# Weight loading and turning moved inside the tower's program; a rearranged pixel load; one projection one tile later

## The diff under test

1. There is no `prepare` block. The tower's program has a `start` on each engine. PE turns the 6 token groups, then runs `tok` of pair 0 with each contraction piece as soon as its weights and pixels are there, then turns the 10 matrix groups, then `turn_h`. The 8 pattern groups are turned in the first pair, where the even `f` tiles would stand. The banks are those of the FFN.
2. The raw token weights and matrices lie in a tile `shared`, whose bytes are also k, v, gate and work. `patch` has one half only, and the `b` steps stand after `tok` in the list.
3. A pixel DMA takes whole patch rows: per partition 4 image rows in one run of 896 words instead of two runs of 448. It takes 16 patch rows, 2 of them from before the image's channel, so all 32 partitions of a quarter are filled and `pad` goes. For the very first channel of the first image the two rows come from elsewhere, in a DMA of their own. The token weights are loaded in runs of 96 words, in an order that fits.
4. SP loads the token weights, half of pair 0's pixels, the patterns, then pair 1. ACT loads the other half of pair 0, the five matrices and the biases.
5. In the list, `o1` and `o2` stand earlier, `b0` to `b2` between `tok` and `turn_g`, and `wo` after `f9` instead of `f8`.

```diff
 class Pixels:
+    BEFORE = 2
     def __init__(self, nc, ctx, s, x):
+        self.x = x.rearrange("n c (r g i) w -> (n c r) g (i w)", g=4, i=4)
...
-    def load(self, sp, p, j, c):
-        s, slot = self.s, self.slot(j, c)
-        for n in range(PAIR):
-            at = p * PAIR + n
-            img = self.x[at:at + 1] if isinstance(p, int) else self.x[bass.ds(at, 1)]
-            rows = img[:, c].rearrange("n (r h g i) w -> g r (n h) (i w)", h=2, g=4, i=2)
-            for g in range(4):
-                first = g * self.QUARTER + n * s.rows
-                sp.dma_start(self.raw[first:first + s.rows, slot].rearrange("r h i w j -> r h (i w j)"),
-                             rows[g]).then_inc(self.raw_in[slot], 16)
+    def load(self, eng, p, j, c, n):
+        s, slot, rows = self.s, self.slot(j, c), self.QUARTER // PAIR
+        first = ((p * PAIR + n) * s.chans + c) * s.rows - self.BEFORE
         for g in range(4):
+            at = g * self.QUARTER + n * rows
+            into = self.raw[at:at + rows, slot].rearrange("r h i w j -> r (h i w j)")
+            if isinstance(first, int) and first < 0:
+                eng.dma_start(into[0:-first], self.x[0:-first, g]).then_inc(self.pad_in, 16)
+                eng.dma_start(into[-first:], self.x[0:first + rows, g]).then_inc(self.raw_in[slot], 16)
+            else:
+                where = slice(first, first + rows) if isinstance(first, int) else bass.ds(first, rows)
+                eng.dma_start(into, self.x[where, g]).then_inc(self.raw_in[slot], 16)
...
-        patch = [sb(f"patch_{n}", [P, 2, s.ksubs, T2], F32R) for n in ("hi", "lo")]
+        patch = [sb(f"patch_{n}", [P, s.ksubs, T2], F32R) for n in ("hi", "lo")]
...
-            "kvu0 kvu1 q f0 kvu2 o0 kvu3 f1 kvu4 b0 kvu5 f2 kv b1 f3 f4 heads tok f5 o1 f6 f7 turn_g b2 "
-            "f8 b3 wo f9 o2 f10 b4 norm turn_h f11 f12 b5 f13 f14 turn_x f15 keep").split()]
+            "kvu0 kvu1 q f0 kvu2 o0 kvu3 f1 kvu4 o1 kvu5 f2 kv o2 f3 f4 heads tok f5 b0 f6 b1 f7 b2 turn_g "
+            "f8 b3 f9 wo b4 f10 norm turn_h f11 b5 f12 f13 f14 turn_x f15 keep").split()]
...
             for what, n in ORDER:
+                if what == "f" and not before and n % 2 == 0 and "pat" in steps:
+                    steps["pat"](PAT_GROUPS[n // 2])
...
+            if "start" in steps:
+                steps["start"]()
+            for what, n in ORDER:
+                if what in "ob" and what in steps:
+                    steps[what](1, 1, n)
             run_pair(steps, 0, 0, before=False)
...
         @block.tensor
         def _(pe):
+            def start():
+                pe.wait_ge(consts, 5)
+                for n in TOK_GROUPS:
+                    turn_weights(n)
+                tok(0, 0)
+                for n in MAT_GROUPS:
+                    turn_weights(n)
+                turn_h(0, 0)
...
         @block.scalar
         def _(act):
+            def start():
+                for c in range(CHANS):
+                    loaded_pixels.load(act, 0, 0, c, 1)
+                for m in range(5):
+                    act.dma_start(mat_nat[:, m], mats[m].rearrange("(e p) d -> p e d", p=P)).then_inc(mats_in[m], 16)
...
+                for c in range(CHANS):
+                    for ks in (2 * c, 2 * c + 1):
+                        weights_high(ks)
+                    for ks in (2 * c, 2 * c + 1):
+                        split_pixels(0, 0, ks)
+                act.wait_ge(bias_made, 1)
+                tok(0, 0)
+                for n in MAT_GROUPS:
+                    weights_high(n)
+                copy_h(0, 0)
...
             def split_pixels(p, j, ks):
                 act.wait_ge(pixels_turned, CHANS * p + ks // 2 + 1)
                 if ks == 0:
-                    since(act, tok_done, 2 * p - 2)
+                    since(act, tok_done, 2 * p)
```

More of the change, by code:

```diff
@@ L102, in __init__ @@
         self.pad_in = ctx.enter_context(nc.semaphore("pad_in"))
-        assert PAIR * s.rows <= self.QUARTER and s.patch == 4 * P // self.QUARTER
+        assert PAIR * (s.rows + self.BEFORE) == self.QUARTER and s.patch == 4 * P // self.QUARTER
     def slot(self, j, c):
         return j * self.s.chans + c
[L108 to L113, removed]
-        for g in range(4):
-            at = g * self.QUARTER + used
-            eng.dma_start(self.raw[at:at + spare].rearrange("p s h i w j -> p (s h i w j)"), some).then_inc(self.pad_in, 16)
@@ L131, in prepare @@
[L131 to L240, removed]
-                    pe.wait_ge(pat_in, 16)
-                elif m < 4:
-                    pe.wait_ge(centred, m + 1)
-                else:
-                    pe.wait_ge(mats_in[m], 16)
-                if n >= 4:
-                    pe.wait_ge(low, n - 3)
-                for e, piece in enumerate(src):
-                    last = pe.transpose(banks[n % 4][:, e * P:(e + 1) * P], piece, w.ident[:])
-                last.then_inc(turned, 1)
@@ L371, in run_all @@
         def run_all(eng, steps):
-            for j in range(2):
-                for what, n in ORDER:
-                    if what in "ob" and what in steps:
-                        steps[what](j, j, n)
-                if j == 0:
-                    for what in ("tok", "turn_h"):
-                        if what in steps:
-                            steps[what](0, 0)
+            if "start" in steps:
[3 more added lines that the diff above has]
+                    steps[what](1, 1, n)
             run_pair(steps, 0, 0, before=False)
@@ L408, in load @@
                     sp.wait_ge(pixels_turned, CHANS * (p - 2) + c + 1)
-                    loaded_pixels.load(sp, p, j, c)
+                    for n in range(PAIR):
+                        loaded_pixels.load(sp, p, j, c, n)
             def store(i, j):
@@ L434, in _, with turn_weights @@
         def _(pe):
+            def turn_weights(n):
+                kind, src, _ = groups[n]
+                m = (n - s.ksubs) // s.halves
+                if kind == "tok":
+                    pe.wait_ge(tok_in, 16 * 2 * s.halves)
+                elif kind == "pat":
+                    pe.wait_ge(pat_in, 16)
+                elif m < 4:
+                    pe.wait_ge(centred, m + 1)
+                else:
+                    pe.wait_ge(mats_in[m], 16)
+                if n >= FFN_BANKS:
+                    pe.wait_ge(wt_low, n + 1 - FFN_BANKS)
+                for e, piece in enumerate(src):
+                    last = pe.transpose(fb[n % FFN_BANKS][:, e * P:(e + 1) * P], piece, w.ident[:])
+                last.then_inc(wt_turned, 1)
+            def start():
[6 more added lines that the diff above has]
+                turn_h(0, 0)
             def tok(i, j):
                 p = 2 * i + j
-                pe.wait_ge(patch_low, s.ksubs * (p + 1))
+                first = isinstance(p, int) and p == 0
+                if not first:
+                    pe.wait_ge(patch_low, s.ksubs * (p + 1))
                 for m in range(s.halves):
@@ L444, in tok @@
                     for ks in range(s.ksubs):
+                        if first and m == 0:
+                            pe.wait_ge(wt_low, ks + 1)
+                            pe.wait_ge(patch_low, ks + 1)
                         for a, b in passes(*w.tok, *patch):
-                            last = pe.matmul(gb[TOK[m]][:, 0:T2], a[:, ks, m * P:(m + 1) * P], b[:, j, ks],
+                            last = pe.matmul(gb[TOK[m]][:, 0:T2], a[:, ks, m * P:(m + 1) * P], b[:, ks],
                                              start=n == 0, stop=n == 3 * s.ksubs - 1)
```

125 lines of the change are left out of this document (110 added, 15 removed).

## The program it belongs to

```python
h = patches(x, 16) @ tok_W.T + tok_b + position        # 64 x 196 tokens x 256
n = layernorm(h)
q, k = relu(n @ Wq.T) / 4, relu(n @ Wk.T) / 4          # 16 heads of 16
v, u = n @ Wv.T, silu(n @ Wu.T)
h = h + (srms_norm(q @ (k.T @ v)) * u) @ Wo.T          # linear attention, per head
acts = gelu(layernorm(h) @ input_patterns.T).mean(1)   # 64 x 2048
# route: top 256 of 2048 -> process weights -> top 128 of 1024, softmax -> values
#        -> output weights -> top 256 of 2048 -> one vector of 256 per image
out = h + vector[:, None, :]
```

## Baseline

| | us |
|---|---|
| median of 3 runs (1791.88 to 1796.01) | 1794.66 |
| the profiled execution | 1792.7 |
| its span, first to last instruction | 1790.7 |
| first kvu matmul of pair 0 / of pair 1 | 86.26 / 128.65 |

### Its profile

One profiled execution on the slowest core, in us unless ns is written; L12 is line 12 of the kernel. 1 busy time (PEld: TensorE's weight loads), 2 busy tenths in 40 slices (PEclk: granted clock), 3 DMA queues, 4 the chain that ended last, 5 costly groups with the idle time before them and its releaser, 6 DMA issues. The chain is left out here.

```text
span 1790.7 us, 32340 instructions
## 1 busy us (share of the span) xinstructions
PE 1523.7 (85%) x10035; PEld 1461.8 (82%) x10035; DVE 1026.3 (57%) x2479; ACT 879.0 (49%) x3121; POOL 107.8 (6%) x240
## 2 busy tenths in 40 slices
PE   1479999999999999999999999999999996572133
PEld 1369999999999999999999999999999996431122
DVE  2365555555555555555555555555555443736776
ACT  1235555555555555555555555555555545511320
POOL 0010000000000000000000000000000000000000
PEclk8699999999999999999999999999999998585567
DMA  5211111111111111111111111111100002485008
GB/s 99 82 54 43 41 39 36 36 36 37 37 37 37 37 37 37 37 36 36 36 36 36 36 36 36 36 37 37 37 24 9 10 13 77 142 203 142 0 22 266
DMA packets 80357, 94.19 MB, mean 53 GB/s; under 512 B 12977, under 2 KB 78513, under 8 KB 79281
## 3 DMA queue, kind: packets, MB, share of 16 engines
q1 hardware_dynamic: 79744, 93.40, 18.8%
q10 hardware_dynamic: 576, 0.35, 0.2%
HBM read 68.01 MB, written 25.69 MB: 52 GB/s over the span
## 5 line engine op out<-in xcount | busy, mean ns | idle before, releaser
L641 ACT ACTIVATE ffn<-ffn 128x196 f32<-128x196 f32 x1024 | 332.7, 325 | 254.4 <-PE ffn L557 253.9
L557 PE MATMUL ffn<-x_t_hi,pat_w_hi 128*128 128x392 f32 x1024 | 362.0, 353 | 1.7 <-DVE x_t_lo L765 1.7
L557 PE MATMUL ffn<-x_t_lo,pat_w_hi 128*128 128x392 f32 x1024 | 350.1, 342 | 0.0
L557 PE MATMUL ffn<-x_t_hi,pat_w_lo 128*128 128x392 f32 x1024 | 348.7, 340 | 0.0
L490 PE MATMUL gen<-qkvu_w_hi,h_t_hi 128*98 128x256 f32 x768 | 216.2, 282 | 5.4 <-ACT q_t L599 5.1
L490 PE MATMUL gen<-qkvu_w_hi,h_t_lo 128*98 128x256 f32 x768 | 216.2, 282 | 0.0
L490 PE MATMUL gen<-qkvu_w_lo,h_t_hi 128*98 128x256 f32 x768 | 215.7, 281 | 0.0
L641 ACT ACTIVATION_READ_ACCUMULATOR ffn<-ffn 128x1 f32 x1024 | 196.2, 192 | 0.0
L557 PEld LDWEIGHTS ffn<-x_t_hi,pat_w_hi 128*128 128x128 f32 x1024 | 192.7, 188 | 2.0 <-DVE x_t_lo L765 2.0
L557 PEld LDWEIGHTS ffn<-x_t_lo,pat_w_hi 128*128 128x128 f32 x1024 | 193.1, 189 | 0.0
L557 PEld LDWEIGHTS ffn<-x_t_hi,pat_w_lo 128*128 128x128 f32 x1024 | 192.8, 188 | 0.0
(11 more groups left out here) (192 smaller groups left out, 2753.4 us busy)
## 6 DMA issues: line engine op xcount, KB each, us to landing
raw<-in_x_dram SPq DMA_DIRECT2D x768, 49.0 KB
h_dram<-h SPq DMA_DIRECT2D x128, 98.0 KB
process_nat<-ocess_input_weights_dram SPq DMA_DIRECT2D x8, 1024.0 KB, 4.8
process_t<-h_dram SPq DMA_DIRECT2D x4, 1568.0 KB
out_dram<-process_t SPq DMA_DIRECT2D x8, 784.0 KB
h_early<-h_dram SPq DMA_DIRECT2D x3, 1568.0 KB
out_dram<-h_early SPq DMA_DIRECT2D x6, 784.0 KB
pat_nat<-_ffn_input_patterns_dram SPq DMA_DIRECT2D x1, 2048.0 KB, 8.3
```

The source lines that it names most:

```text
L557: last = pe.matmul(fb[f % FFN_BANKS][:, 0:T2], a[:, d, f * P:(f + 1) * P], b[:, d, :], start=n == 0, stop=n == 3 * s.halves - 1)
L641: last = act.activation(cols, cols, ACT.Gelu, accum_out=gelu_sum[:, par, at:at + 1])
```

## Forecast, written ahead of the run

PE was taken to bound the loop, waiting only at `wo`; the first 59 us hung on SP's pixel DMA issues. 1792.7 less 51 (start and pair 0) and 15 (loop) gave 1726.7, said as 1727 us, range 1710 to 1756.

## Timing with the edit

Faster: a run takes 4.1% less time than it did.

The changed kernel takes 1720.64 us (median of 4 runs, 1717.48 to 1721.65) beside 1794.01 for the kernel before (1791.88 to 1796.01): a ratio of 0.9588, 95% interval 0.9571 to 0.9605. Forecast were 1727 and a range of 1710 to 1756. The profiled execution took 1720.63, with a span of 1718.9; it is compared here with the 1792.7 and 1790.7 of before.

The account below looks back on a forecast made before the run.

Parts of the forecast that it names:

- issue of a single-run pixel DMA in the start: Start, SP and ACT queues: one issue taken as 0.42 us, between bounds of 0.33 and 0.965.
- token weights there, first transpose on DVE: Start: token weights landed by 11.1 us, channel 0's pixels by 11.0, DVE's first transpose near 11.
- first kvu of pair 0: End of the start: pair 0's first kvu matmul at 33.7 us, 52.6 earlier than before.
- pattern groups in pair 0: Pair 0: eight groups, 5.5 us on DVE, some 4 in idle time; 1.5 charged, 5.5 if none were covered.
- gap ahead of `wo`, and won per pair: Loop, PE between its FFN tile and `wo`: gap falls from 0.69 to 0.17 us, 0.52 won per pair.
- won behind pair 1's first kvu: Loop: 0.52 us per pair, 28 pairs and one or two beside them, 15 us won.
- the sum: Whole kernel: 1792.7 less 51 (start and pair 0) and 15 (loop) is 1726.7, said as 1727 us.
- the forecast's upper bound: Loop: at most the whole gap ahead of `wo` is won, 0.69 x 29 = 20 us.
- The DMA's price: Rival, start: a pixel DMA still takes 0.965 us, 12.5 lost, 1739 us; chance 0.2.
- The sub-rival: Start: descriptor generation locked per queue, 12 more issues in line, 12 us, 1751; a quarter of the DMA price rival's chance.
- The gap did not stay: Rival, loop ahead of `wo`: ACT's and DVE's delay eats f9's cover, only the start is won, 1742 us; chance 0.16.
- the slower rival: Loop: three `b` steps before `turn_g` make a new wait, gap some 2.2 us, 44 lost against 51 won; chance 0.03.

Follow-up runs that it names:

- e8: The changed kernel with the eight pattern groups turned in the start, ahead of `turn_h`, none in the first pair; 1727.53 us, ratio 0.9621.
- e1: The kernel before with only the change's single-run pixel loads and token-weight loads, `prepare` staying a block of its own; 1773.59 us, ratio 0.9881.
- e2: The changed kernel with its 16-row pixel DMAs split into two runs of 448 words, token weights in runs of 384 words; 1724.99 us, ratio 0.9602.
- e7: The changed kernel with pair 1's `o` and `b` steps ahead of the first pair alternating by channel as before; 1725.95 us, ratio 0.9608.
- e3: The changed kernel with `wo` back right behind `f8`, all else kept; 1753.06 us, ratio 0.9763.
- e4: The kernel before with `wo` moved behind `f9` and nothing else; 1771.27 us, ratio 0.9865.
- e5: The changed kernel with `b0`, `b1` behind `turn_g`, `b2`, `b3` behind `wo`, `b4`, `b5` behind `turn_h`; 1710.49 us, ratio 0.9526.
- e6: e5 with ACT's two bias loads issued ahead of its five matrices; 1709.12 us, ratio 0.9510.

## Looking back

### Why the prediction was right, step by step

| step | forecast | measured |
|---|---|---|
| issue of a single-run pixel DMA in the start | 0.42 | 0.420 on SP, 0.442 on ACT |
| token weights there, first transpose on DVE | 11.1, 11.0 | 8.61, 11.87 |
| first kvu of pair 0 | 33.7 | 34.25 |
| pattern groups in pair 0 | +1.5 | +1.3 (e8) |
| the rest of pair 0 | 0 | -4.24 |
| gap ahead of `wo`, and won per pair | 0.17, 0.52 | 0.21, 0.55 |
| won behind pair 1's first kvu | 15 | 16.85 |

**Start.** The issue's price and the size held, the size in part by luck, since two errors cancel. DVE was done with the three channels at 20.17 (22.69 less its wait), where 21.9 was forecast, and then waited 2.52 us for the biases, which the sum left out: they are the last of ACT's issues, and DVE needs them ahead of the row means. Behind that the path was another than forecast: the sum had the row means mostly beside `tok` and ACT's copies in the way, but PE waited 3.50 for DVE's lo parts, which stand behind the row means, at 30.09. SP's queue was slower than forecast behind the patterns: the changed kernel's longest pixel issue took 7.2 us, in e1, where the patterns come last, 1.7. Pair 2 was issued at about 40 instead of 30, and still no transpose waited for it; at e2's price of 592 ns they waited 3 us.

**Pair 0.** This is the term that was mis-sized, by 4.44 us: +1.5 was charged, and the pair became 2.94 shorter. What the sum missed is a consequence of the moved `o` steps ahead of the first pair, where the list's `o` and `b` run for pair 1: three `o`, then six `b`, with ACT's hi parts beside the transposes. The prediction weighed that move in the loop alone. Split at the end of PE's wait for `q_t` and at `wo`, pair 0 took, in us:

| | first kvu to the end of that wait | to `wo` | to pair 1's kvu |
|---|---|---|---|
| before | 10.23 | 22.18 | 9.98 |
| changed | 6.89 | 22.12 | 10.44 |
| e7, old order | 10.43 | 24.30 | 10.44 |
| e8, no groups | 7.68 | 21.11 | 9.34 |

The gain lies in the first stretch, and the old order gives all of it back there. By e7 the order is worth 5.7 in all, of which the 0.7 of slower matmuls at its head may be chance (e3, with the changed kernel's steps in pair 0, has 0.5 of it). With the old order the pattern groups would have cost 2.8 (45.17 against the 42.39 of before), and without the groups the order would be worth 4.26 (e8's 38.13 against 42.39), the size of the error; both hold only if nothing else in pair 0's list counts, which no run separates. The charge of 1.5 met the 1.3 of e8, but that was in part luck: it was charged for DVE's work outside idle time, and most of the 1.3 lies in a stretch that ran at the lower clock.

**Loop.** The gap came out at 0.20 to 0.22 against 0.17, by the steps foreseen: ACT's `g_t_hi` starts behind the third `b`, DVE's `g_t_lo` right behind its third lo part. There are 31 pairs behind that mark and 29 were counted; 31 times 0.55 would be 17.05, and 16.85 was won. e4 shows that the forecast's upper bound, the whole 0.69, was to be had without the `b` steps.

**Rivals.** The DMA's price did not stay, and both halves of the shape matter (e2). The sub-rival by which the two queues would share one issuer is not seen: SP's 14-row DMAs took 314 to 326 ns while ACT was issuing, and 314 to 338 in e1, where ACT issues no pixels; 16-row ones took a median of 420 in the start of both. The gap did not stay; the slower rival's mechanism, `b` steps that hold up `g_t_lo`, is real and costs 0.32 per pair by e5 (by the square 0.23, or 0.51 without f9 in the gap), far below the price at which it would decide.

**Sum.** 1726.7 + 0.55 (start) - 4.44 (pair 0) - 1.85 (loop) - 0.3 (1.7 us around the span instead of 2.0) = 1720.7, but for rounding the profiled execution's 1720.63.

### What to carry to other kernels

Where a queue's issues set a stage, look at the shape of the DMA before its bytes: with 14% more bytes in one run per partition and 16 rows an issue took 420 ns instead of 812 in the start, worth 21 us in the old order of issues. Read such a price in the stage where it counts: the median over the whole run, 316 ns, is the loop's. When steps of a list are moved for the loop, follow the same list through the first and last pass as well, where its neighbours are others: the largest error of this prediction lay there. And a gap that is covered on PE by a tile should not be paid back by work put ahead of the engines that end the gap; here the same work behind `turn_g` (e5, e6) gave a ratio of 0.9510 in place of 0.9588.
